# Rounded rows transposed by a transfer instead of by TensorE, in an adaptive-norm transformer layer

### What is the reference?

```python
mod = (_silu(L0_c) @ L0_wmod).reshape(8, 6, 1, -1)
sa, ca, ga, sb, cb, gb = (mod[:, i] for i in range(6))
ga, gb = (... sign(g) * max(|g|, 0.25) ...)
h = _layernorm(x) * (1 + ca) + sa
x = x + ga * attention(h)                      # 16 heads, causal, T5 bias, softmax
h = _layernorm(x) * (1 + cb) + sb
act_scale = 127.0 / max(max(|h|, axis=-1), 1e-5)
h_dq = clip(round(h * act_scale), -128, 127) / act_scale
x = x + gb * (einsum('bsi,oi->bso', h_dq, w) + bias)      # w = ternary * weight_scale
```

### What does the change do?

For tiles 0 to 11 the transposes on TensorE (T2) go. A new item TD has SyncE issue one transposing transfer of the tile's fp16 rows from q16 into qTh, which lies on the same bytes as qT; a new item TC has VectorE take the constant off there, in place, from fp16 to bf16. The next rounding waits for the transfer instead of for TensorE's transposes, and a transfer waits until F of two tiles before has read its half of qT. The last four tiles keep TensorE's transposes. The lags in BEHIND change, and the feed-forward of the third chunk gets the same order of groups as the other two.

```diff
--- before.py
+++ after.py
@@ -45,6 +45,7 @@
 PSUM_KINDS = ("T1", "K", "Q", "V", "O", "T2", "F", "MG", "WB", "SD")
 
 
+
 def _blk(qc, d, which):
 
     return BLOCK_NO[which, max(qc, 1), d]
@@ -52,9 +53,9 @@
 
 
 
-BEHIND = {1: (("Z2", 3), ("H2", 7), ("AM", 9), ("QZ", 12), ("B", 14), ("T2", 15)),
-          2: (("Z2", 3), ("H2", 6), ("AM", 8), ("QZ", 10), ("B", 12), ("T2", 13)),
-          3: (("Z2", 2), ("H2", 3), ("AM", 4), ("QZ", 5), ("B", 6), ("T2", 7))}
+BEHIND = {1: (("Z2", 3), ("H2", 6), ("AM", 8), ("QZ", 10), ("TD", 10), ("B", 12), ("TC", 16)),
+          2: (("Z2", 3), ("H2", 6), ("AM", 8), ("QZ", 9), ("TD", 9), ("B", 11), ("TC", 14)),
+          3: (("Z2", 1), ("H2", 2), ("AM", 3), ("QZ", 4), ("TD", 4), ("B", 5), ("TC", 8))}
 
 
 def _feed_forward(qc, between):
@@ -66,10 +67,7 @@
 
     b = [list(x) for x in between]
     groups = two("O", t0) + two("O", t1) + b[0]
-    if qc < 2:
-        groups += two("O", t2) + two("F", t0) + b[1] + two("F", t1) + two("O", t3) + two("F", t2) + b[2] + two("F", t3)
-    else:
-        groups += two("F", t0) + b[1] + two("O", t2) + two("F", t1) + b[2] + two("O", t3) + two("F", t2) + two("F", t3)
+    groups += two("O", t2) + two("F", t0) + b[1] + two("F", t1) + two("O", t3) + two("F", t2) + b[2] + two("F", t3)
     parts = [("part", g, i) for g in groups for i in range(PARTS)]
     at = {}
     for t in (t0, t1, t2, t3):
@@ -173,7 +171,7 @@
     seq += [v[24], *_norms(7), *v[25:27], *_columns(7), *v[27:32], k3[0]]
     seq += _feed_forward(1, [k3[1:3], k3[3:5], q3[0:2]]) + q3[2:3]
     fill |= _spread(seq, 2, 2.0)
-    seq = [q3[3], k3[5], q3[4], k3[6], q3[5], k3[7]] + _feed_forward(2, [[], q3[6:7], q3[7:8]])
+    seq = [q3[3], k3[5], q3[4], k3[6], q3[5], k3[7]] + _feed_forward(2, [[], q3[6:8], []])
     fill |= _spread(seq, 3, 2.0)
     after = _last_feed_forward(12)
     return before, fill, after
@@ -357,7 +355,8 @@
         x2, at_x2 = sb("x2", [128, 3, D], F32)
         h2, at_h2 = sb("h2", [128, 2, D], BF16)
         q16, at_q = sb("q16", [128, D], F16)
-        qT, _ = sb("qT", [128, 2, D], BF16)
+        qT, at_qt = sb("qT", [128, 2, D], BF16)
+        qTh = place("qTh", [128, 2, D], F16, at_qt)
         a2r, at_r = sb("a2r", [128, D], BF16)
         b2r, _ = sb("b2r", [128, D], BF16)
         cBr, _ = sb("cBr", [128, D], BF16)
@@ -480,6 +479,7 @@
         t_tau, t_m1, t_ht, t_k, t_q, t_v = (sem(n) for n in ("t_tau", "t_m1", "t_ht", "t_k", "t_q", "t_v"))
         t_wb, t_s, t_pv, t_o, t_t2, t_f = (sem(n) for n in ("t_wb", "t_s", "t_pv", "t_o", "t_t2", "t_f"))
         t_mk, t_sd, t_rb = sem("t_mk"), sem("t_sd"), sem("t_rb")
+        l_qt = sem("l_qt")
         t_c1, a_m1, v_q16 = sem("t_c1"), sem("a_m1"), sem("v_q16")
 
         v_set, a_sil, a_tau, v_m1, v_ht, v_k, v_q, a_v = (
@@ -534,10 +534,8 @@
                 e.wait_ge(v_rec, 2 * NP * NQC - 1)
             elif g[0] == "O":
                 e.wait_ge(v_o, NTH[g])
-            elif g[0] == "T2" and g[1] < 12:
-                e.wait_ge(v_qt, NTH[g])
             elif g[0] == "T2":
-                e.wait_ge(a_qt, NTH[g] - 12)
+                e.wait_ge(a_qt, NTH[g])
             elif g[0] == "F":
                 e.wait_ge(v_y, NTH[g])
 
@@ -755,7 +753,7 @@
             def transposed_integers(t):
                 pb = bank(("T2", t), F16)
                 rounded_wait(e, t)
-                if t == 0:
+                if t == 12:
                     e.wait_ge(l_eyeh, 16)
                 for c in range(NCH):
                     m = e.transpose(pb[:, 128 * c:128 * (c + 1)], q16[:, 128 * c:128 * (c + 1)], eyeh[:])
@@ -764,7 +762,10 @@
             def ternary(t, half, first, end):
                 if first == 0:
                     bank(("F", t, half))
-                    out_wait(e, ("T2", t))
+                    if t < 12:
+                        e.wait_ge(v_qt, t + 1)
+                    else:
+                        out_wait(e, ("T2", t))
                     if t == 0:
                         e.wait_ge(v_wf, 8)
                 pb = out_of(("F", t, half))
@@ -1060,7 +1061,7 @@
 
             def integers(t):
                 e.wait_ge(v_sc, 3 * t + 2)
-                e.wait_ge(t_t2, t)
+                e.wait_ge(l_qt, 16 * t)
                 e.tensor_scalar(q16[:], h2[:, t % 2, :], srs[:, t % 2:t % 2 + 1], float(ROUND),
                                 ALU.mult, ALU.add).then_inc(v_q16, 1)
 
@@ -1071,10 +1072,9 @@
                 e.tensor_add(xr(t), xr(t), cBr[:]).then_inc(v_b, 1)
 
             def out_integers(t):
-                e.wait_ge(t_t2, t + 1)
-                if t >= 2:
-                    e.wait_ge(t_f, 2 * (t - 1))
-                e.tensor_scalar(qT[:, t % 2, :], out_of(("T2", t), F16),
+
+                e.wait_ge(l_qt, 16 * (t + 1))
+                e.tensor_scalar(qT[:, t % 2, :], qTh[:, t % 2, :],
                                 float(ROUND), None, ALU.subtract).then_inc(v_qt, 1)
 
             def out_ternary(t, half):
@@ -1133,8 +1133,8 @@
                     invert_last()
                 elif of[0] == "O":
                     out_projected(*of[1:])
-                elif of[0] == "T2" and of[1] < 12:
-                    out_integers(of[1])
+                elif item[0] == "TC":
+                    out_integers(item[1])
                 elif of[0] == "F":
                     out_ternary(*of[1:])
 
@@ -1206,7 +1206,7 @@
                              bias=snmb[:, t % 2:t % 2 + 1]).then_inc(a_z2, 1)
 
             def out_integers(t):
-                e.wait_ge(t_t2, t + 1)
+                e.wait_ge(t_t2, t - 11)
                 e.wait_ge(t_f, 2 * (t - 1))
                 e.activation(qT[:, t % 2, :], out_of(("T2", t), F16), AF.Identity, bias=-ROUND, scale=F1).then_inc(a_qt, 1)
 
@@ -1230,8 +1230,10 @@
 
             def integers(t):
                 e.wait_ge(v_sc, 3 * t + 2)
-                if t:
-                    e.wait_ge(t_t2, t)
+                if 0 < t <= 12:
+                    e.wait_ge(l_qt, 16 * t)
+                elif t:
+                    e.wait_ge(t_t2, t - 12)
                 e.activation(q16[:], h2[:, t % 2, :], AF.Identity, bias=ROUND,
                              scale=srs[:, t % 2:t % 2 + 1]).then_inc(a_q, 1)
 
@@ -1250,7 +1252,7 @@
                     rows2(item[1])
                 elif item[0] == "out" and item[1] in HT_BY_A:
                     out_transposes(item[1][1])
-                elif item[0] == "out" and item[1][0] == "T2" and item[1][1] >= 12:
+                elif item[0] == "out" and item[1][0] == "T2":
                     out_integers(item[1][1])
                 elif item[0] == "out" and item[1][0] == "V":
                     out_values(*item[1][1:])
@@ -1410,8 +1412,16 @@
                 e.dma_start(out=srb[:, n % 2, :],
                             in_=AP(drec, 1024 * (n % 2), [[512, 2], [0, 64], [1, 512]])).then_inc(l_rb[n % 2], 16)
 
+            def integers_to_columns(t):
+                rounded_wait(e, t)
+                if t >= 2:
+                    e.wait_ge(t_f, 2 * (t - 1))
+                e.dma_start_transpose(out=qTh[:, t % 2, :].rearrange("p (c r) -> p c r", r=128), in_=q16[:]).then_inc(l_qt, 16)
+
             for item in ORDER:
-                if item[0] == "SU" and item[1] < len(STEPS) - 1:
+                if item[0] == "TD":
+                    integers_to_columns(item[1])
+                elif item[0] == "SU" and item[1] < len(STEPS) - 1:
                     sums_to_columns(item[1])
                 elif item[0] == "NR":
                     inverses_to_rows(item[1])
```

### What does the profiler show before the change?

One profiled execution on the slowest core, in us unless ns is written; L12 is line 12 of the kernel. 1 busy time (PEld: TensorE's weight loads), 2 busy tenths in 40 slices (PEclk: granted clock), 3 DMA queues, 4 the chain that ended last, 5 costly groups with the idle time before them and its releaser, 6 DMA issues.

```text
span 736.5 us, 11743 instructions; the slowest of 8 cores (722.0 to 736.5 us)
## 1 busy us (share of the span) xinstructions
PE 596.3 (81%) x3041; PEld 249.5 (34%) x3041; DVE 363.3 (49%) x741; ACT 408.8 (56%) x492; POOL 103.1 (14%) x215
## 2 busy tenths in 40 slices
PE   1566778789796987689989977998989898989856
PEld 0442333334342322234433322333333333333322
DVE  3212345454235768655642366654233654554585
ACT  2032553445354653665777755766777778886042
POOL 6342012223121002001110010000000000000110
PEclk9969899999998998999999999999999999999998
DMA  7999956849777360245630102324630020302002
GB/s 219 329 219 212 246 176 151 199 131 278 193 148 161 110 131 13 38 94 106 124 81 10 23 9 35 88 71 87 107 39 7 9 66 8 95 9 94 30 29 85
DMA packets 36266, 78.45 MB, mean 107 GB/s; under 512 B 12510, under 2 KB 16510, under 8 KB 34798
## 3 DMA queue, kind: packets, MB, share of 16 engines
q0 software_dynamic: 16240, 51.87, 30.8%
q1 hardware_dynamic: 19966, 25.84, 12.4%
HBM read 82.22 MB, written 10.02 MB: 125 GB/s over the span
## 4 chain that ended last, share of the span: by engine, by line
PE 40%; DMA 17%; issue 13%; DVE 13%; ACT 13%; POOL 2%; SPq 1%; DVEq 1%; ACTq 0%; POOLq 0%
PE p_o L708 10%; PE p_f L626 8%; ACT sP L1162 8%; PE p_s L687 6%; DMA wo_s<-wqk 5%; PE p_f L772 4%; PE p_f L726 4%; DMA drec<-srec 3%; DMA dtau<-staub 3%; PE p_f L640 3%; DMA wmb<-wmb 3%; DVE x L1025 2%; DMA x<-x 1%; DVE sam L1046 1%; ACT rows L1175 1%
## 5 line engine op out<-in xcount | busy, mean ns | idle before, releaser
L1162 ACT ACTIVATE sP<-p_s 128x1024 bf16<-128x1024 f32 (+1 forms) x320 | 271.1, 894 | 125.3 <-PE p_s L687 123.6
L708 PE MATMUL p_o<-sP,sV 128*65 128x512 bf16 (+3 forms) x640 | 149.6, 356 | 9.6 <-DVE sP L977 7.5
L977 DVE TENSOR_TENSOR sP<-sP,sE 128x480 bf16<-128x480 bf16 (+2 forms) x152 | 51.7, 360 | 156.4 <-ACT sP L1162 155.7
L687 PE MATMUL p_s<-sQ,sK 64*128 64x512 bf16 (+3 forms) x640 | 94.6, 355 | 19.2 <-ACT sP L1162 17.8
L626 PE MATMUL p_f<-hT,wqk_s 128*128 128x512 bf16 x368 | 92.1, 384 | 8.4 <-DVE sQ L888 4.2
L708 PEld LDWEIGHTS p_o<-sP,sV 128*65 128x65 bf16 x640 | 57.9, 111 | 88.5 <-issue 63.7
L640 PE MATMUL p_f<-wv_s,hT 128*128 128x512 bf16 x240 | 60.8, 393 | 13.4 <-DVE b2r L916 7.0
L772 PE MATMUL p_f<-wf_s,qT 128*128 128x512 bf16 x208 | 53.6, 386 | 6.7 <-DVE x L1025 3.9
L726 PE MATMUL p_f<-wo_s,sQ 128*128 128x512 bf16 x213 | 58.0, 394 | 0.0
L687 PEld LDWEIGHTS p_s<-sQ,sK 64*128 64x128 bf16 x640 | 24.6, 94 | 97.7 <-issue 95.0
L626 PEld LDWEIGHTS p_f<-hT,wqk_s 128*128 128x128 bf16 x368 | 34.9, 99 | 51.6 <-issue 16.4
(11 more groups left out here) (140 smaller groups left out, 607.6 us busy)
## 6 DMA issues: line engine op xcount, KB each, us to landing
wmb<-wmb POOLq DMA_DIRECT2D x32, 512.0 KB, 10.1
wqk_s<-wqk POOLq DMA_DIRECT2D x40, 256.0 KB, 5.2
wma<-wma POOLq DMA_DIRECT2D x8, 1024.0 KB, 22.6
x<-x SPq DMA_DIRECT2D x15, 512.0 KB, 4.6
out<-x SPq DMA_DIRECT2D x15, 512.0 KB, 2.8
sx<-x POOLq DMA_DIRECT2D x10, 512.0 KB, 18.0
srb<-drec SPq DMA_DIRECT2D x31, 128.0 KB
sx_first<-x POOLq DMA_DIRECT2D x6, 512.0 KB, 31.4
```

Source lines behind the costliest of these rows:

```text
L687: m = e.matmul(p_s[s % 2][:, 512 * hb + qoff:512 * (hb + 1)], sK[o:o + 64, kt // 4, d, 128 * (kt % 4):128 * (kt % 4 + 1)], sQ[qc % 2][o:o ...
L708: m = e.matmul(p_o[0:65, 512 * hb + qoff:512 * (hb + 1)], sV[:, kt, 2 * d + hb, :], sP[:, s % 4, hb, qoff:512], start=(kt == 0), stop=(kt ...
L977: e.tensor_mul(sP[:, s % 4, :, lo:lo + width], sP[:, s % 4, :, lo:lo + width], sE[:, 2 * d:2 * d + 2, skip:skip + width]).then_inc(v_p, 1)
L1162: e.activation(sP[:, s % 4, :, qoff:512], p_s[s % 2][:].rearrange("p (h j) -> p h j", h=2)[:, :, qoff:512], AF.Exp, bias=EXPB, scale=F1).t ...
```

### How long did it take before?

| | before |
|---|---|
| median of 3 runs | 736.02 us (735.91 to 738.75) |
| the profiled execution | 738.3 us, span of its slowest core 736.5 us |
| busy in that span: TensorE, VectorE, ScalarE, GpSimd | 596.3, 363.3, 408.8, 103.1 us |
| the chain that ended last, by engine | TensorE 40%, DMA 17%, issue 13%, VectorE 13%, ScalarE 13% |
| SyncE's queue (hardware_dynamic) | 19966 packets, 25.84 MB, 12.4% of 16 engines' span |
| load of one 512 KB tile of x by SyncE, from issue to landing | 4.6 us |

### What happened to the run time?

Slower: a run takes 1.2% more time than it did.

| | before | after |
|---|---|---|
| median | 737.38 us (735.91 to 741.24, 4 runs) | 747.58 us (745.42 to 748.42, 4 runs) |
| ratio | | 1.0122, 95% interval 1.0087 to 1.0156 |
| spans of the cores, profiled execution | 722.0 to 736.5 us | 730.7 to 746.8 us |
| mean granted clock of the cores, the same | 0.951 to 0.973 | 0.927 to 0.949 |

A forecast was written before the change was run, and what follows sets the result against it. TensorE was taken to set the pace between about 295 and 690 us, with ScalarE pacing some steps. 8 us saved minus 3 given back made 5 us, so 731 us, 8 in 10 between 722 and 746.

The forecast's parts named there:

- 8 us saved: Attention with woven fill, 295 to 690 us: transposes and waits removed from TensorE, ceiling 12.4 us, two thirds counted, 8 us.
- 4 to 7 us: Each tile's 256 KB transposing transfer: landing time estimated from a plain 512 KB load's 4.6 us.
- the 3 us given back for the wait: Tiles 0 to 11: VectorE's wait for transfers and SyncE's queueing, set at 3 us against the 8 saved.
- a lead only for the last chunk of queries: Last stretch: 210 us hold 96 parts of fill, 2.2 us each, so four parts lead by about 9 us.
- 0.98 to 1.00: TensorE's granted clock between about 295 and 690 us, where it was busy 347 of 390 us.
- Tile 10: Its transfer waits for tile 8's feed-forward, with the conversion right behind, so VectorE stands still for a whole transfer.
- SyncE's denominators: SyncE's queue: denominators also queue behind a late rounding; no size of its own, within the 3 us given back.
- The rival ending: Transfers of about 12 us hold VectorE 4 us in twelve tiles, adding 24 us: 752 us; slower overall 0.28.

### Why was the prediction wrong?

The main cause: the transfer is not dear, but VectorE waits for it in the middle of its own queue. In the slowest core of the changed kernel it stood still 19.3 us for eight landings; the median landing took 4.1 us. At the conversions of tiles 2 and 7, and in seven of eight cores of tile 3, that held up work that TensorE needed at once. TensorE stopped, for 5.0 us at the worst, and its granted clock then fell, there to 0.54 for 6.8 us. The attention steps that the change touches (from the 73rd to the 320th exponential) took 384.7 us, against 369.1 before. With the transfers left out they took 362.6 us; with eleven transfers of the same size kept in the queue, and next to no waiting for them, 366.2.

- **What is removed.** The prediction counted 8 us saved from TensorE's transposes and their waits. With the transfers left out (VectorE converting untransposed rows, at the new lags) the kernel was 1.0% faster than before, 0.0098 x 737 = 7 us (4 to 10 us by its interval). That size was right, as what is left once the transfer and its wait are gone.
- **How long a transfer takes.** 4 to 7 us was estimated; 3.0 to 8.1, median 4.1, was measured. The Trainium skill's page "VectorE: DVE Perf Modes", in "The three transpose paths", gives 1309 ns for a 128x128 block by DMA, and eight of them in a row would be an estimate of 10.5 us; the 4.1 us measured for a transfer of eight blocks is far below it, and the measurement decides. The longest landings stood 0.5 us behind a 512 KB load in the same queue: with the loads put behind the transfers, the three landings of 8.0, 6.4 and 5.6 us in one core became 3.5, 3.2 and 3.8.
- **The step that failed: the 3 us given back for the wait.** The prediction worked out a lead only for the last chunk of queries, four parts of TensorE's fill or about 9 us; earlier leads it called shorter and gave no number. In the last chunk little was lost, 161.2 us instead of 159.8. The loss lies ahead of it, from the 73rd to the 193rd exponential: 223.5 us instead of 209.3. The 9 us were wrong too: the 96 parts that they were worked out from stand in the last chunk, which took 160 us before and not 210, so four parts are 6.7 us. And a lag in parts fixes where an item stands in the common order, not when VectorE gets there: VectorE goes through its own few items between rounding and conversion as soon as their inputs allow. In the slowest core it was ready for the twelve conversions 0.5 to 7.2 us after the issue, and in the last chunk 2.1 to 7.1. At tile 2, with a lag of six parts, it was ready after 1.2 us and waited 7.05. In place of the 3 us the runs showed 2.2% of the time, some 16 us, between the kernel with the transfers and the one without; with transfers kept but not waited for, 18.5 us of the attention steps' 22.1 came back in the traces, and some 6 us in the time.
- **What the wait holds.** The prediction looked at who needs the transposed rows, which is the feed-forward, many parts later. What stopped TensorE at tile 2 was what stood behind the conversion in VectorE's order: numerators that free TensorE's output bank. At tile 7 it was the converted rows themselves (4.0 us), and at tile 3 mostly VectorE's next evictions (3.2 us in one core). With tile 2's conversion alone moved eight parts back, the eight attention steps there took 14.3 us again instead of 21.6, in every core of the trace.
- **The clock.** The prediction took 0.98 to 1.00 as given. After the stops it fell. In the eight steps at tile 2 the same 73 matmuls took 7.8 us longer: 4.9 us of it idle, 3.0 us busy time at the lower clock. All eight cores have half clock there after the change; before it, without the transfers, and with tile 2's conversion moved, none has. Over the attention steps that the change touches, 35.8 us passed at half clock, against 10.2 before and 13.7 without transfers. The Trainium skill's page "TensorE: Matmul & The Clock Gate", in "Part 1", says that the throttled clock is the default and that activity releases it; the 0.54 behind 5.0 us of idle TensorE agrees.
- **Tile 10 and the denominators.** The prediction had VectorE wait a whole transfer at tile 10, since that transfer waits for an earlier feed-forward; it waited 0.45 us in the slowest core. It also had SyncE's denominators queue behind a late rounding; VectorE's wait for them was 2.7 us in the slowest core, 5.0 in the slowest core before.
- **The rival ending.** The prediction's strongest way to end slower, 752 us by a 12 us transfer, was near the measured 747.58 us by another road: a third of that transfer time, but waited for where it hurts. That the figure came near is luck.

Left open: the whole time doesn't follow the traces in full. With eleven transfers kept, ahead of the stores, and next to no waiting for them, the kernel measured 1.0042 (1.0 to 1.0084) of the time before, and not the 0.990 of the kernel without transfers. In that run SyncE's queue was held up, and VectorE waited 6.1 us for rows of x in the slowest core; the changed kernel shows no such wait. Whether this is all of the 1.4% isn't shown. And moving tile 2's conversion saved 8.2 us of the attention steps in the trace, but nothing that the time shows (1.0138, 1.007 to 1.0205). The changed lags were not the cause by themselves: with them and no transfers the kernel was faster than before. With them and the transposes on TensorE it was 2.3 to 2.6% slower, and why is open.

### What carries over to other kernels?

A wait for a transfer stops everything behind it in its engine's queue, so look at what stands behind the wait, and at when the engine gets there by its own work, rather than at the distance in another engine's work. Too early stops the waiting engine (19.3 us here), too late stops the reader (25.0 us, and 3.5% over the time before, with all conversions moved to just ahead of their use); the place between has to be found tile by tile. The Trainium skill's page "DMA: Bandwidth & Descriptors", in "Rules for kernel authors", says to issue a transfer early, compute, and wait late: moving tile 2's wait by eight parts agrees in the trace, where its eight steps fell from 21.6 to 14.3 us, and the run with all conversions at the last moment shows where "late" ends. Keep bulk loads from standing just ahead of a transfer that somebody waits for, and see who waits for what then comes later: with the loads behind the transfers, VectorE waited 4.1 us for one of them.

### What did the runs show of the hardware?

- One transposing transfer of 128 x 1024 two-byte values, SBUF to SBUF, took 1.2 to 1.8 us to issue on SyncE's queue in the slowest core of the changed kernel and landed in 3.0 us at the least, 4.1 in the median. In the run that had them ahead of the stores the median was 3.1 in core 0.
- Converting fp16 to bf16 on VectorE from SBUF took 0.43 us for 128 x 1024, against 0.69 from PSUM before.
- A stop of TensorE of 5.0 us cost 7.8 us in core 0 for the same 73 matmuls (22.15 instead of 14.32 us): the rest came after the stop, where 6.8 us ran at a granted clock of 0.54.
- A 512 KB load issued 0.5 us ahead in the same queue made the landing of the 256 KB transfer 5.6 to 8.0 us in one core, against 3.2 to 3.8 with the load behind it.
